# The embedding's product of a vision tower from high and low parts, the weights' low parts on GpSimd

## The chip, the cores and the metric

The kernel runs on one core of a Trainium2 chip. The metric is the device time of one execution in microseconds; a kernel's time is the median of its runs. The engines are PE (TensorE, with PEld its weight load), DVE (VectorE), ACT (ScalarE), POOL (GpSimd) and SP (SyncE, which here only issues transfers). They run side by side, each through its own queue in order, and wait for each other by semaphores.

## The reference, cut to what matters

64 images of 96 x 96 pixels with 3 channels are cut into 36 patches each; a learned projection, a class token and position embeddings make 37 tokens of width 256. Four residual layers follow: causal attention with 16 heads, a mixture of eight experts with the top one, a recurrent (Mamba 2) layer, and a mixture with the top two. The change touches the first step, and where the attention's weights are prepared:

```python
patches = patches.transpose(0, 2, 4, 1, 3, 5).reshape(Bc, nh * nw, PATCH_DIM)   # 768 values a patch
tokens = jnp.einsum('bnp,dp->bnd', patches, W) + b
tokens = jnp.concatenate([cls, tokens], axis=1)
h = tokens + pos_embedding
h = h + attention(layernorm(h), Wq, Wk, Wv, Wo, bo)
```

## The kernel before, in words

Tokens go in NT = 22 tiles of TT = 111 (three images). The whole kernel is a row of stages with a barrier between them; each stage has one program per engine. Inside a stage, `run` (line 44) unrolls a loop over the tiles as a software pipeline: a list of (lag, function) pairs, and in step t each function is called in the order of the list for tile t - lag. The first `head` steps are written out; the rest run in a hardware loop. `reused` (line 69) waits until a buffer's earlier user is through.

The stage `embed` (line 359) does this for tile i. SP loads the patches, already laid out as 6 chunks (KP) of 128 x 111, into one of NP = 4 buffers; a buffer is free when the product of the tile four before is done (`embedded`). TensorE's `project` multiplies each chunk by the chunk of the weights `tok_wT` (128 x 256) in float32 and sums in PSUM (`psE`, two buffers, free when VectorE's `add` has read them). One float32 product leaves two records in the trace. VectorE's `add` (L433) adds bias and position (`base`) into h, `statistics` (L234, L238) takes mean and variance, GpSimd's `inverse` (L245 and L248, two steps of one column each) makes 1/sqrt(variance + epsilon), VectorE's `normalise` (L282) makes ln_xn, TensorE's `turn` (L292) transposes it, and ScalarE's `keep` (L301) copies it into xT. The lags are 0 for product, add, statistics and inverse, 1 for normalise, 3 for turn and keep.

Beside this, attention's matrices Wq, Wk, Wv and Wo (128 x 2048 each) are loaded by transfers that ScalarE issues (`load_ahead`, in steps 0, 2, 4 and 6, each behind a wait for that step's product) and split: from step 13 on ScalarE rounds one matrix a step to fp32r (`highs`, L345), and VectorE subtracts that from the matrix (`lows`, L354). With both parts, a product in three fp32r products (high x high, high x low, low x high) comes near a float32 one; attention (L602) and the experts' second product (L1927) are made so. Attention's TensorE program waits for all low parts (`split.low_done`, line 591).

## Time and profile before

| | us |
|---|---|
| median of 3 runs | 1583.36 (1580.97 to 1584.52) |
| the profiled execution | 1579.21, its span 1577.4 |
| TensorE busy in the span | 1309.2 (83%) |
| VectorE, ScalarE, GpSimd busy | 925.5, 789.3, 463.4 |
| the embedding's product, TensorE busy | 62.7 |
| last step of the stage `embed` ends | 75.10 |

The trace has the start and the duration of every instruction, and for the idle time before it what ended that wait. The stage in question is the first 5% of the span, so the shares of the whole say little about it; its timeline and its windows are read instead. Waits are given behind an arrow: `[1.34 <-PE psE L412]` means that the engine sat idle for 1.34 us, until TensorE's line 412 had finished with psE.

### The profile page before, as it was taken

Reading aid. Unit: us, or ns where it says so; the run is one execution under the profiler, and the core shown is the slowest. Engines: PE = TensorE matmul, PEld = TensorE weight load, DVE = VectorE, ACT = ScalarE, POOL = GpSimd, SP = SyncE. Lnnn points to the kernel's source line nnn. Section 1 sums busy time; section 2 is a strip of 40 time slices with the busy share of each in tenths; the row PEclk is TensorE's granted clock in tenths of the full one; section 3 lists DMA queues with packets and bytes.
Section 4 is the critical chain, followed back from the end, with each engine's and each line's share of the span. In section 5 each row is a group of like instructions: output and inputs, shape, how many; then the busy total and the mean of one; then the engine's idle time right before and its main releaser. Section 6 shows DMA issues by size and latency. Waiting matters only on the chain. (4 is left out here: it accounts for less than half of the span.)

```text
span 1577.4 us, 30672 instructions
## 1 busy us (share of the span) xinstructions
PE 1309.2 (83%) x10198; PEld 1165.7 (74%) x10198; DVE 925.5 (59%) x1428; ACT 789.3 (50%) x1580; POOL 463.4 (29%) x547
## 2 busy tenths in 40 slices
PE   8899999999994399994648988888681699999990
PEld 6698888888883399994536666665481699999980
DVE  3636666656573455555556668676557255555555
ACT  1334444444441277882644544543250577887770
POOL 2400111111111122222255477575410222222224
PEclk9999999999997699997579999999985899999995
DMA  8300000000002345423000000000010512241226
GB/s 255 96 2 1 7 8 10 7 7 7 8 10 68 130 148 163 136 93 75 21 0 0 1 1 1 1 1 0 1 64 1 198 61 72 97 153 37 91 90 192
DMA packets 44673, 91.21 MB, mean 58 GB/s; under 512 B 10780, under 2 KB 31033, under 8 KB 39976
## 3 DMA queue, kind: packets, MB, share of 16 engines
q1 hardware_dynamic: 36008, 67.50, 13.4%
q0 software_dynamic: 6720, 18.36, 3.6%
q10 hardware_dynamic: 1856, 4.19, 0.7%
q8 instruction: 53, 0.87, 0.2%
q14 instruction: 36, 0.29, 0.1%
HBM read 189.51 MB, written 16.60 MB: 131 GB/s over the span
## 5 line engine op out<-in xcount | busy, mean ns | idle before, releaser
L1914 PE MATMUL ffn_ps<-ffn_xbT,ffn_w 128*128 128x128 f32 x2240 | 266.5, 278 | 2.2 <-DMA ffn_bias<-in_b 2.2
L1914 PEld LDWEIGHTS ffn_ps<-ffn_xbT,ffn_w 128*128 128x128 f32 x2240 | 260.5, 195 | 2.9 <-issue 2.7
L1980 DVE TENSOR_TENSOR ffn_hid_low<-ffn_hid,ffn_hid_high 128x1024 fp32r<-128x1024 f32 x70 | 85.8, 1226 | 206.7 <-ACT ffn_hid_high L1956 206.7
L1950 ACT ACTIVATE ffn_hid<-ffn_ps,ffn_bias 128x128 f32<-128x128 f32 x560 | 159.7, 369 | 93.8 <-PE ffn_ps L1914 93.8
L1985 DVE TENSOR_TENSOR ffn_w_low<-ffn_w,ffn_w_high 128x2048 fp32r<-128x2048 f32 x70 | 160.5, 2292 | 38.0 <-ACT ffn_w_high L1962 38.0
L1927 PE MATMUL ffn_ps<-ffn_w_high,ffn_hid_high 128*128 128x256 f32 x560 | 167.1, 298 | 13.4 <-issue 6.7
L1822 POOL DMA_INDIRECT ffn_y_rows<-ffn_yb,ffn_target x70 | 69.3, 990 | 346.0 <-DVE ffn_yb L1974 346.0
L1927 PE MATMUL ffn_ps<-ffn_w_low,ffn_hid_high 128*128 128x256 f32 x560 | 161.0, 288 | 0.0
L1927 PE MATMUL ffn_ps<-ffn_w_high,ffn_hid_low 128*128 128x256 f32 x560 | 160.9, 287 | 0.0
L1962 ACT ACTIVATE ffn_w_high<-ffn_w 128x2048 fp32r<-128x2048 f32 x70 | 133.2, 1902 | 0.0
L1927 PEld LDWEIGHTS ffn_ps<-ffn_w_high,ffn_hid_high 128*128 128x128 f32 x560 | 109.4, 195 | 19.4 <-issue 19.2
L1813 POOL DMA_INDIRECT ffn_xb<-ffn_x_rows,ffn_source x70 | 68.3, 976 | 150.3 <-POOLq L96 111.3
L1927 PEld LDWEIGHTS ffn_ps<-ffn_w_high,ffn_hid_low 128*128 128x128 f32 x560 | 110.0, 196 | 0.0
L1927 PEld LDWEIGHTS ffn_ps<-ffn_w_low,ffn_hid_high 128*128 128x128 f32 x560 | 109.9, 196 | 0.0
L569 POOL TENSOR_SCALAR attn_ra<-attn_mv 111x1 f32<-111x1 f32 x22 | 4.2, 192 | 324.2 <-DVE attn_mv L832 324.2
L736 ACT ACTIVATE pT<-psT 111x444 f32<-111x444 f32 x88 | 47.5, 540 | 81.8 <-PE psT L655 81.4
L789 DVE TENSOR_REDUCE top<-psS 111x8 f32<-111x888 f32 x44 | 47.6, 1083 | 67.4 <-PE psS L644 67.4
L725 ACT ACTIVATE qk<-psP 128x444 f32<-128x444 f32 x88 | 47.7, 542 | 63.8 <-PE psP L602 63.6
L1956 ACT ACTIVATE ffn_hid_high<-ffn_hid 128x1024 fp32r<-128x1024 f32 x70 | 74.1, 1059 | 2.2
L1258 POOL TENSOR_TENSOR m_R_high<-upto,dA_high 111x888 fp32r<-111x888 f32 x22 | 42.3, 1922 | 94.3 <-PE psSeg L1381 94.3
L1938 ACT ACTIVATE ffn_xbT<-ffn_psX 128x256 f32<-128x256 f32 x70 | 25.4, 363 | 87.6 <-PE ffn_psX L1901 87.6
L412 PE MATMUL psE<-tok_wT,patches 128*111 128x256 f32 x264 | 62.7, 390 | 7.9 <-DMA tok_wT<-in_tok_WT 4.8
(261 smaller groups left out, 3369.6 us busy)
## 6 DMA issues: line engine op xcount, KB each, us to landing
ffn_w<-in_W SPq DMA_DIRECT2D x140, 1024.0 KB
ffn_bias<-in_b SPq DMA_DIRECT2D x70, 128.0 KB
patches<-in_patchesT SPq DMA_DIRECT2D x22, 333.0 KB
ffn_yg<-ffn_y_rows SPq DMA_DIRECT2D x21, 288.0 KB, 4.0
ffn_x_rows<-attn_xr SPq DMA_DIRECT2D x22, 111.0 KB
ffn_x_rows<-ln_xn SPq DMA_DIRECT2D x22, 111.0 KB
out<-h SPq DMA_DIRECT2D x7, 288.0 KB
ffn_xb<-ffn_x_rows,ffn_source POOLq DMA_INDIRECT x70, 2.9
```

The lines of the kernel that those rows point to most:

```text
L412: mm = nc.tensor.matmul(psE[0:TT, k % 2, 0:D], patches[:, k, kc, :], wT[:, kc, :], start=kc == 0, stop=kc == KP - 1)
L725: nc.scalar.activation(qk[:, (k // 2) % 2, 2 * n:2 * n + 2, :], psP[:, qk_unit(t, n) % 2, 0:4 * TT].rearrange("p (c t) -> p c t", c=2), AC ...
L789: nc.vector.tensor_reduce(tv.rearrange("q (p j) -> q p j", p=2), src, AX.X, ALU.max)\
L1813: pool.indirect_dma_start(xb[:, b % 2, j, :], None, self.x_rows, bass.IndirectOffsetOnAxis(ap=self.source[:, at:at + 1], axis=0))\
L1822: pool.indirect_dma_start(self.y_rows, bass.IndirectOffsetOnAxis(ap=self.target[:, at:at + 1], axis=0), yb[:, d % 2, j, :], None).then_inc ...
L1914: mm = nc.tensor.matmul(ps1[:, (s * NU + u) % 4, q * BLOCK:(q + 1) * BLOCK], w1[:, s, kc, f * 128:(f + 1) * 128], xbT[:, s, kc, :], start= ...
L1927: mm = nc.tensor.matmul(ps2[:, (s * SUB + j) % 2, 0:D], x[:, s, f, j * 128:(j + 1) * 128], w[:, s, f, :], start=f + m == 0, stop=f == KF - ...
L1950: ins = nc.scalar.activation(hid[:, f, :], ps1[:, (s * NU + u) % 4, q * BLOCK:(q + 1) * BLOCK], ACT.Silu, bias=bias1[:, s, f:f + 1])
L1956: nc.scalar.activation(hidh[:, s, :, :], hid[:, :, :], ACT.Copy).then_inc(hid_high, 1)
L1962: nc.scalar.activation(w2h[:, s, :, :], w2[:, s, :, :], ACT.Copy).then_inc(w2_high, 1)
L1980: nc.vector.tensor_tensor(hidl[:, k % 2, :, :], hid[:, :, :], hidh[:, k % 2, :, :].bitcast(F32), ALU.subtract).then_inc(hid_low, 1)
L1985: nc.vector.tensor_tensor(w2l[:, k % 2, :, :], w2[:, k % 2, :, :], w2h[:, k % 2, :, :].bitcast(F32), ALU.subtract).then_inc(w2_low, 1)
```

## The change

The patches of each tile are split into a high part (`ph`, fp32r, ScalarE) and a low part (`pl`, VectorE's `patch_rest`), three buffers each, and the embedding's weights likewise once (in three parts). `project` makes 18 fp32r products a tile in place of 6 float32 ones. The pipeline's lags become: normalise 3, add, statistics and inverse 1, turn 4, keep 5, load_ahead 1; VectorE's order in a step is patch_rest, normalise, add, statistics. The matrices' high parts come one step earlier (SPLIT_AT = 12), and their low parts are made by GpSimd in eight halves of 1024 columns a lane, one in each of steps 13 to 20, behind `inverse`. All 22 steps are written out (HEAD = NT). Attention's TensorE program waits for eight halves.

```diff
@@ -355,6 +355,20 @@
                                                   ALU.subtract).then_inc(self.low_done, 1)
         return fn
 
+    def half_lows(self, pool, raw, at):
+
+        def fn(i, k):
+            if isinstance(i, int) and i in range(at, at + 2 * len(self.NAMES)):
+                n, half = divmod(i - at, 2)
+                w = self.NAMES[n]
+                mid = self.shape(w)[1] // 2
+                part = slice(half * mid, (half + 1) * mid)
+                pool.wait_ge(self.high_done, n + 1)
+                self.g["nc"].gpsimd.tensor_tensor(self.low[w][:, part], raw[w][:, part],
+                                                  self.high[w][:, part].bitcast(F32),
+                                                  ALU.subtract).then_inc(self.low_done, 1)
+        return fn
+
 
 def embed(g, small, weights, split):
 
@@ -364,11 +378,13 @@
         NP = 4
         raw = Loads(g, "qkv", c, [(n + "_raw", Split.shape(n), a[n].rearrange("(c p) n -> p c n", p=128))
                                   for n in Split.NAMES])
-        SPLIT_AT = 13
-        HEAD = SPLIT_AT + len(Split.NAMES) + 1
+        SPLIT_AT = 12
+        HEAD = NT
         raw_of = {w: raw[w + "_raw"] for w in Split.NAMES}
         wT = sb("tok_wT", [128, KP, D], c=c)
+        wTh, wTl = (sb("tok_wT_" + part, [128, KP, D], F32R, c=c) for part in ("high", "low"))
         patches = sb("patches", [128, NP, KP, TT], c=c)
+        ph, pl = (sb("patches_" + part, [128, 3, KP, TT], F32R, c=c) for part in ("high", "low"))
         base = sb("base", [128, D], c=c)
         pos = sb("pos", [128, D], c=c)
         psE = pb("psE", [128, 2, 512], c=c)
@@ -376,6 +392,8 @@
         WPARTS = 3
         wT_in = [sem(f"wT_in{j}", c) for j in range(WPARTS)]
         span = KP // WPARTS
+        patch_high, patch_low = (sem("patch_" + n, c) for n in ("high", "low"))
+        wT_high, wT_low = (sem("wT_" + n, c) for n in ("high", "low"))
         mhalf_set = sem("mhalf_set", c)
         base_done = sem("base_done", c)
         embedded = sem("embedded", c)
@@ -404,42 +422,56 @@
         @block.tensor
         def _(pe):
             def project(i, k):
-                pe.wait_ge(patches_in[k], (i - k) * (16 // NP) + 16)
+                pe.wait_ge(patch_low, i + 1)
                 reused(pe, h_done, i, 2)
                 for kc in range(KP):
                     if isinstance(i, int) and i == 0 and kc % span == 0:
-                        pe.wait_ge(wT_in[kc // span], 16)
-                    mm = nc.tensor.matmul(psE[0:TT, k % 2, 0:D], patches[:, k, kc, :], wT[:, kc, :],
-                                          start=kc == 0, stop=kc == KP - 1)
+                        pe.wait_ge(wT_low, kc // span + 1)
+                    for n, (p, w) in enumerate(((ph, wTh), (ph, wTl), (pl, wTh))):
+                        mm = nc.tensor.matmul(psE[0:TT, k % 2, 0:D], p[:, i % 3, kc, :], w[:, kc, :],
+                                              start=kc + n == 0, stop=kc == KP - 1 and n == 2)
                 mm.then_inc(embedded, 1)
             def turn(i, k):
                 if isinstance(i, int) and i == 0:
                     pe.wait_ge(loaded, 48)
                 ln.turn(pe, i, k)
-            run(pe, NT, NP, [(0, project), (3, turn)])
+            run(pe, NT, NP, [(0, project), (4, turn)], HEAD)
 
         @block.vector
         def _(dve):
             nc.vector.memset(g["mhalf"][:, :], -0.5).then_inc(mhalf_set, 1)
             nc.vector.memset(g["epsilon"][:, 0:1], 1e-5).then_inc(mhalf_set, 1)
             nc.vector.memset(g["epsilon"][:, 1:2], 1e-6).then_inc(mhalf_set, 1)
-            dve.wait_ge(loaded, 48)
-            nc.vector.tensor_tensor(base[0:TT, :], base[0:TT, :], pos[0:TT, :], ALU.add).then_inc(base_done, 1)
-            dve.wait_ge(base_done, 1)
-            nc.vector.tensor_copy(g["identb"][:, :], ident[:, :]).then_inc(base_done, 1)
+
+            def patch_rest(i, k):
+                dve.wait_ge(patch_high, i + 1)
+                nc.vector.tensor_tensor(pl[:, i % 3, :, :], patches[:, k, :, :],
+                                        ph[:, i % 3, :, :].bitcast(F32), ALU.subtract).then_inc(patch_low, 1)
+                if isinstance(i, int) and i == 0:
+                    for j in range(WPARTS):
+                        at = slice(j * span, (j + 1) * span)
+                        dve.wait_ge(wT_high, j + 1)
+                        nc.vector.tensor_tensor(wTl[:, at, :], wT[:, at, :], wTh[:, at, :].bitcast(F32),
+                                                ALU.subtract).then_inc(wT_low, 1)
+                    dve.wait_ge(loaded, 48)
+                    nc.vector.tensor_tensor(base[0:TT, :], base[0:TT, :], pos[0:TT, :], ALU.add)\
+                        .then_inc(base_done, 1)
+                    dve.wait_ge(base_done, 1)
+                    nc.vector.tensor_copy(g["identb"][:, :], ident[:, :]).then_inc(base_done, 1)
 
             def add(i, k):
                 dve.wait_ge(embedded, i + 1)
                 nc.vector.tensor_tensor(h[0:TT, i, :], psE[0:TT, k % 2, 0:D], base[0:TT, :],
                                         ALU.add).then_inc(h_done, 1)
-            run(dve, NT, NP, [(0, add), (0, lambda i, k: ln.statistics(dve, i, k, h_done)),
-                              (1, lambda i, k: ln.normalise(dve, i, k)), (0, split.lows(dve, raw_of, SPLIT_AT))],
-                HEAD)
+            run(dve, NT, NP, [(0, patch_rest), (3, lambda i, k: ln.normalise(dve, i, k)), (1, add),
+                              (1, lambda i, k: ln.statistics(dve, i, k, h_done))], HEAD)
 
         @block.gpsimd
         def _(pool):
             pool.wait_ge(mhalf_set, 3)
-            run(pool, NT, NP, [(0, lambda i, k: ln.inverse(pool, i, k))])
+
+            run(pool, NT, NP, [(1, lambda i, k: ln.inverse(pool, i, k)),
+                               (0, split.half_lows(pool, raw_of, SPLIT_AT + 1))], HEAD)
 
         @block.scalar
         def _(act):
@@ -452,7 +484,17 @@
             def matrices(i, k):
                 if isinstance(i, int) and i == SPLIT_AT:
                     raw.wait(act)
-            run(act, NT, NP, [(3, lambda i, k: ln.keep(act, i, k)), (0, load_ahead), (0, matrices),
+
+            def patch_highs(i, k):
+                act.wait_ge(patches_in[k], (i - k) * (16 // NP) + 16)
+                reused(act, embedded, i, 3)
+                nc.scalar.activation(ph[:, i % 3, :, :], patches[:, k, :, :], ACT.Copy).then_inc(patch_high, 1)
+                if isinstance(i, int) and i == 0:
+                    for j in range(WPARTS):
+                        at = slice(j * span, (j + 1) * span)
+                        act.wait_ge(wT_in[j], 16)
+                        nc.scalar.activation(wTh[:, at, :], wT[:, at, :], ACT.Copy).then_inc(wT_high, 1)
+            run(act, NT, NP, [(0, patch_highs), (5, lambda i, k: ln.keep(act, i, k)), (1, load_ahead), (0, matrices),
                               (0, split.highs(raw_of, SPLIT_AT))], HEAD)
 
 
@@ -588,7 +630,7 @@
             g["small"].wait(pe)
             pe.wait_ge(mask_done, 1)
 
-            pe.wait_ge(split.low_done, len(Split.NAMES))
+            pe.wait_ge(split.low_done, 2 * len(Split.NAMES))
 
             def free_unit(u):
                 if not (isinstance(u, int) and u < 2):
```

## Rows read from the trace of the kernel before

**Rows 1.** The page's costliest groups: line, engine, shapes, count, busy us, mean ns, idle before.

```profile
L412 PE MATMUL psE<-tok_wT,patches 128*111 128x256 f32 x264 | 62.7, 390 | 7.9 <-DMA tok_wT<-in_tok_WT 4.8
```

**Rows 2.** Windows: length, busy and count of PE, PEld, DVE, ACT, POOL; clock, DMA share, GB/s.

```profile
30.50:44.40 13.90, 13.90 (x71) 11.34 (x70) 6.88 (x20) 1.79 (x5) 4.23 (x10) 1.00 0.66 202
...
77.80:84.70 6.90, 6.55 (x33) 6.58 (x34) 0.00 (x0) 1.08 (x2) 1.68 (x3) 0.54 0.01 2
```

**Rows 3.** Timeline (start us, duration us, engine, line, step) of one steady tile.

```profile
39.06 2.75 PE L412 MATMUL psE<-tok_wT,patches 128*111 128x256 f32 x12
39.07 0.42 DVE L433 TENSOR_TENSOR h<-psE,base 111x256 f32<-111x256 f32 x1 [1.34 <-PE psE L412]
...
40.11 0.41 DVE L282 TENSOR_SCALAR ln_xn<-h,ln_mv,ln_rstd 111x256 f32<-111x256 f32 x1
40.33 0.23 POOL L245 TENSOR_TENSOR ln_rstd<-ln_mv,epsilon 111x1 f32<-111x1 f32 x1 [1.93 <-DVE ln_mv L238]
40.64 0.55 POOL L248 TENSOR_TENSOR ln_rstd<-ln_rstd,mhalf 111x1 f32<-111x1 f32 x1
...
41.66 0.35 PE L292 MATMUL ln_psT<-ident,ln_xn 111*128 111x111 f32 x2
...
41.85 2.75 PE L412 MATMUL psE<-tok_wT,patches 128*111 128x256 f32 x12
...
42.05 0.36 ACT L301 ACTIVATE xT<-ln_psT 128x222 f32<-128x222 f32 x1 [2.43 <-PE ln_psT L292]
```

**Rows 4.** Timeline of TensorE over its first four products.

```profile
4.83 4.91 PE L412 MATMUL psE<-tok_wT,patches 128*111 128x256 f32 x12 [4.83 <-DMA tok_wT<-in_tok_WT]
...
11.52 8.02 PE L412 MATMUL psE<-tok_wT,patches 128*111 128x256 f32 x36 [1.77 <-DMA patches<-in_patchesT]
```

**Rows 5.** Prices: groups of the page, the timeline of an FFN product, GpSimd's nearest line.

```profile
L1980 DVE TENSOR_TENSOR ffn_hid_low<-ffn_hid,ffn_hid_high 128x1024 fp32r<-128x1024 f32 x70 | 85.8, 1226 | 206.7 <-ACT ffn_hid_high L1956 206.7
...
L1962 ACT ACTIVATE ffn_w_high<-ffn_w 128x2048 fp32r<-128x2048 f32 x70 | 133.2, 1902 | 0.0
...
L1956 ACT ACTIVATE ffn_hid_high<-ffn_hid 128x1024 fp32r<-128x1024 f32 x70 | 74.1, 1059 | 2.2
...
550.66 0.28 PE L1927 MATMUL ffn_ps<-ffn_w_low,ffn_hid_high 128*128 128x256 f32 x1
...
551.62 0.28 PE L1927 MATMUL ffn_ps<-ffn_w_high,ffn_hid_high 128*128 128x256 f32 x1
...
L1086 POOL TENSOR_TENSOR wx_low<-wx_raw,wx_high x1: 3419/3419/3419, 781.7 to 781.7; 128x1536 fp32r<-128x1536 f32 x1
```

**Rows 6.** Timeline of the matrices' split, and of the stage's end.

```profile
53.27 2.43 POOL L245 TENSOR_TENSOR ln_rstd<-ln_mv,epsilon 111x1 f32<-111x1 f32 x1 [3.71 <-DVE ln_mv L238]
53.37 2.28 DVE L354 TENSOR_TENSOR Wk_low<-Wk_raw,Wk_high 128x2048 fp32r<-128x2048 f32 x1
...
71.67 0.42 DVE L433 TENSOR_TENSOR h<-psE,base 111x256 f32<-111x256 f32 x1 [1.34 <-PE psE L412]
...
74.74 0.36 ACT L301 ACTIVATE xT<-ln_psT 128x222 f32<-128x222 f32 x1 [0.76 <-PE ln_psT L292]
```

**Rows 7.** Timeline of VectorE beside GpSimd in the recurrent stage.

```profile
825.85 0.62 DVE L1528 TENSOR_TENSOR m_W<-m_W,m_G 111x444 f32<-111x444 f32 x1 [0.80 <-ACT m_W L1465]
...
826.53 1.67 POOL L1258 TENSOR_TENSOR m_R_high<-upto,dA_high 111x888 fp32r<-111x888 f32 x1 [6.76 <-PE psSeg L1381]
827.06 1.62 DVE L1528 TENSOR_TENSOR m_W<-m_W,m_G 111x444 f32<-111x444 f32 x1 [0.59 <-ACT m_W L1465]
...
828.16 2.05 POOL L1258 TENSOR_TENSOR m_R_low<-upto,dA_low 111x888 fp32r<-111x888 f32 x1
...
880.58 1.67 POOL L1258 TENSOR_TENSOR m_R_high<-upto,dA_high 111x888 fp32r<-111x888 f32 x1
880.65 1.75 DVE L1561 TENSOR_SCALAR m_nrm<-m_y,m_mv,m_rs 111x256 f32<-111x256 f32 x1 [3.11 <-POOL m_rs L1277]
```

## The prediction

> **What bounds the kernel now.** The change touches the first stage only (patch embedding and first layer norm, up to 75.1 us, where ScalarE's last copy ends [rows 6]), so everything is read there. First the page: TensorE's product of the embedding is 264 records of one line [rows 1], that is 22 tiles x 6 chunks x 2 records for each float32 product. Then the table of windows: in 30.5 to 44.4 us TensorE is busy 13.90 of 13.90 us at granted clock 1.00 while VectorE has 6.88, ScalarE 1.79 and GpSimd 4.23, and the DMA queues share 0.66 [rows 2]. Then the timeline of one step: product at 39.06, the next at 41.85, period 2.79 us; the turn (two transposes) starts at 41.66 [rows 3]. So 12 records take 41.66 - 39.06 = 2.60 us (0.217 each) and the turn 0.19. TensorE sets the pace; VectorE needs some 1.5 us a step. At the ends it differs. The first product takes 4.91 us for its 12 records where a steady one takes 2.75, and the second waits for its patches until 11.52 [rows 4]. At steps 14 to 17 VectorE makes four low parts of 2.28 us [rows 6], which stretch the steps. And behind the stage's end, in the window of 77.8 to 84.7 us where attention's first products run, the granted clock averages 0.54, near the lower of its two levels (1.2 of 2.4 GHz) [rows 2].
>
> I call S(t) the start of TensorE's product t. In the trace S(1) = 11.52 and S(11) = 39.06 [rows 3, 4].
>
> **Part 1: the product from three fp32r products.** Per tile 18 matmuls take the place of 12 records. Eight fp32r matmuls with 256 moving columns stand 551.62 - 550.66 = 0.96 us apart in the FFN [rows 5], 0.12 each, so 18 take 2.16 us. With the turn a step of TensorE is 2.35 us, 0.44 under the 2.79 of now.
>
> **Part 2: the splitting, per tile.** The high part is 666 elements a lane on ScalarE: between 1.059 us for 1024 and 1.902 for 2048 the slope is 0.823 ns, so 1.059 - 358 x 0.000823 = 0.76 us. The low part on VectorE: 1.226 for 1024 [rows 5] and 2.28 for 2048 [rows 6], slope 1.03 ns, so 1.226 - 0.37 = 0.85 us. VectorE's step: low 0.85, normalise 0.41, and add, statistics and aggregate 1.04 from start to start (39.07 to 40.11) [rows 3]: 2.3. Just under TensorE's 2.35. The other loop: patch_highs(t+1) stands on ScalarE behind keep(t-4), which waits for the turn behind product t-1. From the start of a product: 2.16, turn and latency 0.39 (41.66 to 42.05), keep 0.36, high 0.76, low 0.85, two handovers 0.1 [rows 3, 5] = 4.6 us for two steps, 2.3 each: also just under. I cost the splitting at nothing here, because TensorE's 2.35 covers both loops, by only 0.05; if either cover fails by 0.1 a step, it costs 1 us over 10 steps. GpSimd's pair of small steps takes 40.33 to 41.19 [rows 3], 0.85, and fits. Patches: load t waits for product t-4 as before, but must land within 5.3 us of its issue instead of some 8; the DMA share of 0.66 [rows 2] makes this likely, with 0 to 2 us at risk while the four 1 MB weight loads run. These are now issued one step later on ScalarE, behind a wait for the same product, 0.4 us of its queue each; they are needed only at step 12.
>
> **Part 3: the head.** Patch 0 and the first weights are there at 4.83 [rows 4]. Now high 0.76, three weight highs (512 elements, 0.64 each), lows 0.85 and 3 x 0.69 come first: product 0 can start at 4.83 + 0.76 + 0.03 + 0.85 + 0.69 = 7.1. Its records ran at twice the steady time in the trace; 18 at 0.216 instead of 0.12 give 3.9, end 11.2. The patches of tile 1 landed by 11.52, then 0.76 + 0.85 + 0.1: S(1) = 13.2, 1.7 us later. VectorE's base and its identity copy, queued between the weight lows and patch_rest(1), fall into that gap. The steps S(1) to S(4) have no turn behind them: 3 x 2.16, then 7 x 2.35: S(11) = 13.2 + 6.5 + 16.5 = 36.2, against 39.06: **2.9 us gained**. That TensorE is at its lower clock again for the first product behind a gap is bounded by 0 and 1.7 us (one product at 0.216).
>
> **Part 4: the matrices' split.** ScalarE's four highs (1.90 each) now come at steps 12 to 15. patch_highs(13) waits behind keep(7) and the first high, and no slack covers that. Times from S(11) = 0: turn(7) done 2.55, keep, high until 4.7, patch high until 5.4, low until 6.2: S(13) = 6.3, not 4.7. In the same way S(14) could be 9.0, S(15) 12.6, S(16) 15.3.
> The low halves are the larger matter. Eight subtractions of 1024 elements on GpSimd, one in each of steps 13 to 20. The nearest row is 3.42 us for 1536 [rows 5]; in proportion 2.28, I take 2.25 (bounds 2.1 and 2.5). GpSimd's own step is then 0.85 + 2.25 = 3.1 us. But VectorE and GpSimd exclude each other. In the recurrent stage a VectorE product of two SBUF operands takes 0.62 us alone; begun at 827.06, while GpSimd runs from 826.53 to 828.20, it takes 1.62, to 828.68. GpSimd's next step, 1.67 alone, then takes 2.05: VectorE, already waiting, went first. A normalise, 0.41 alone [rows 3], takes 1.75 when GpSimd started 0.07 us ahead of it [rows 7]. And the lock works the other way too: GpSimd's small add took 2.43 us beside Wk_low [rows 6]. The new patch_rest reads two SBUF operands, normalise is the one shown. add reads PSUM; I leave it out.
> So from step 14 on these run one after another: patch_rest 0.85, normalise 0.33, GpSimd's pair 0.85, the half 2.25 = **4.28 us a step**. The half starts just as VectorE has finished add and statistics, and the next patch_rest, for which product t+2 waits, stands behind it. TensorE's 2.35 is hidden in it. First half: statistics(12) are through at 7.7, the pair 8.5; patch_rest(14) and normalise go first, until 9.7. Eight halves and seven times 2.03 between them: 9.7 + 18.0 + 14.2 = 41.9. Behind the last half normalise(19) waits, 0.35, and behind it add(21) at 42.25. From there the tail is that of now, 71.67 to 75.10 = 3.43 [rows 6]. End: 45.7 from S(11). In the trace it is 75.10 - 39.06 = 36.0. **9.7 us lost**, of which the four VectorE lows that go away are already credited.
>
> A rule of the Trainium skill can be set beside this (SBUF — State Buffer, section "Who interferes with whom"): a VectorE instruction with at most one SBUF input and outside the 2-port modes does not contend. Counted so for normalise, a step would lose 0.33 and the sum 2.6 us; the row with 1.75 us speaks against it here. The same skill (GPSIMD Engine Reference, on choosing the engine) has two-input work about 2x slower than on VectorE; an estimate from that is 2 x 1.226 = 2.45 us for a half, 1.6 us more over eight, inside my bounds.
>
> **Sum.** -2.9 + 9.7 = +6.8 us. On the profiled execution (span 1577.4, 1579.21 with what lies around it) that is 1586.0. The median shown is 1583.36, 4.2 above that execution, so I forecast 1590.0 as the median.
>
> **Rivals.**
> A. *The lock does not bite* (for instance because the halves fall into VectorE's waits for TensorE). Then GpSimd's 3.1 a step alone sets the pace: first half from 8.5, pair(19) done 8.5 + 7 x 3.1 = 30.2, pairs (20), (21) by 34.0, last normalise, turn and copy 1.3: end 35.3 instead of 36.0. Sum -2.9 - 0.7 = -3.6 us, 1579.8: faster. For it: VectorE is free more than half of a step. Against: the half begins with the end of the pair, and the rows show every overlap turned into waiting. It decides from the point at which a GpSimd step falls under 3.4 us (6.8 / 8 = 0.85 less than 4.28).
> B. *The clock.* TensorE is busy 2.35 of 4.28 us in the split, and the clock that was granted behind the stage's end was the lower one for 6.8 us. If the low stretch doubles, or one falls into the first products too, it costs half of 6.8 = 3.4 us, twice 6.8: 1593.4 to 1597. For it: the first product's 4.91 us, the 0.54 of the window. Against: the pause at 9.7 to 11.5 lowered nothing.
> C. *The change doesn't do what it says:* with patches as weights the fp32r products go at 0.216 like the records of now. 18 x 0.216 + 0.19 = 4.08 a step, 10 steps x 1.73 = 17 us more up to S(11), hidden behind the split: 1607. Against: 0.12 is seen in all its FFN rows at the full clock.
> D. *Partial locks:* GpSimd's step between 3.5 and 4.0 us, as when some halves slip into a gap: 8 x 0.3 to 8 x 0.8 less, +0.5 to +4.5 us, 1584 to 1588.
>
> **How the numbers follow.** Forecast 0.55; its own range takes in the half's bounds (8 x -0.15 and 8 x +0.25), the head's clock (up to 1.7), patches landing late (up to 2) and the median's spread of some 2: 1587 to 1595. The others: A 0.15; B 0.13; C 0.03; D 0.14. A measurement of this kernel tells about 0.2% (3.2 us) from no change. Faster by more: over half of A, 0.10. Slower by more: most of the forecast, B, C and half of D, 0.70. Within: 0.20. The range runs from A's 1579.8, a little rounded, to B's 1597: 1580 to 1597.
>
> **What would show it.** In the profile after: products 0.12 us apart from step 1 on and S(11) near 36; periods of 2.35 before step 12 and of about 4.3 from 15 to 21; some patch_rest of 1 to 3 us instead of 0.85, with a GpSimd half ending where they end; the halves themselves 2.25 long or stretched by patch_rest plus normalise; the last copy near 82. Wrong if patch_rest stays 0.85 everywhere while the halves run, if the periods there are 3.1 or less, or if the attention stage, in which nothing changed, differs by more than its clock does.

## The result, and the profile after

The median after the change is 1590.49 us (16 runs, 1585.84 to 1598.88), that of before in the same comparison 1584.03 us (16 runs, 1578.10 to 1588.17). The ratio is 1.0046 [1.0032, 1.0061]: some 7 us slower. The forecast was 1590.0 us. The profiled execution after took 1591.56 us.

The page of the kernel after, its span, four engines and the granted clock in 40 slices:

```profile
span 1589.8 us, 30949 instructions
...
PE 1304.6 (82%) x10330; PEld 1170.9 (74%) x10330; DVE 948.5 (60%) x1449; ACT 805.4 (51%) x1605; POOL 476.2 (30%) x555
...
PEclk9989999999998599998568999999985799999995
```

TensorE's busy time is 4.6 us less than before's 1309.2 and the others' is more, so the program does what it says. Where the time went stands in the stage's groups (line, engine, operation, shapes, count; busy, mean ns; idle time before them and its releasers), here of the first 88 us of the kernel after:

```profile
L431 PE MATMUL psE<-tok_wT_high,patches_high 128*111 128x256 f32 x132 | 41.1, 311 | 24.1 <-DVE patches_low L448 17.5 <-DVE tok_wT_low L454 6.4
L448 DVE TENSOR_TENSOR patches_low<-patches,patches_high 128x666 fp32r<-128x666 f32 x22 | 27.1, 1232 | 13.2 <-ACT patches_high L491 13.1
L491 ACT ACTIVATE patches_high<-patches 128x666 fp32r<-128x666 f32 x22 | 16.5, 755 | 16.7 <-DMA patches<-in_patchesT 10.6 <-PE psE L431 5.8 <-issue 0.2
```

TensorE, which set the pace before [rows 2, 3], now waits 17.5 us for low patches; VectorE in turn waits 13.1 us for high ones, and ScalarE 10.6 us for the transfers. The low patches average 1232 ns where one alone takes 850. The windows of the kernel after (first product at a lower clock; steady part; matrices' split; one product in it; attention's first products; columns as in [rows 2]):

```profile
14.20:17.60 3.40, 3.40 (x20) 3.40 (x19) 1.21 (x3) 0.27 (x1) 1.22 (x2) 0.57 0.72 278
20.00:42.00 22.00, 20.23 (x164) 19.05 (x163) 17.36 (x42) 9.01 (x16) 7.82 (x17) 1.00 0.84 273
49.60:83.00 33.40, 21.99 (x167) 20.74 (x165) 29.24 (x41) 11.23 (x19) 27.35 (x24) 0.95 0.32 82
62.00:65.40 3.40, 3.40 (x19) 3.40 (x19) 2.00 (x5) 0.00 (x0) 2.24 (x3) 0.57 0.02 5
85.90:96.10 10.20, 6.71 (x33) 6.40 (x33) 0.39 (x1) 1.44 (x3) 3.35 (x4) 0.52 0.01 2
```

In the split TensorE is busy 66% of the time, VectorE 88% and GpSimd 82%. A part of both is waiting for the other that is recorded as work, as the timeline shows (start, duration, engine, line). Of the kernel after: product 1, the first late patches, S(12) to S(13), the first half with the first stretched low patch, the pair of rows that bind S(16), two steps near the end of the split, and the stage's last copy:

```profile
13.75 0.55 PE L431 MATMUL psE<-tok_wT_high,patches_high 128*111 128x256 f32 x1 [3.26 <-DVE patches_low L448]
...
17.46 0.28 PE L431 MATMUL psE<-tok_wT_high,patches_high 128*111 128x256 f32 x1
17.58 0.29 PE L431 MATMUL psE<-tok_wT_low,patches_high 128*111 128x256 f32 x1
...
39.45 0.76 ACT L491 ACTIVATE patches_high<-patches 128x666 fp32r<-128x666 f32 x1 [1.68 <-DMA patches<-in_patchesT]
...
47.50 0.37 PE L431 MATMUL psE<-tok_wT_high,patches_high 128*111 128x256 f32 x1 [1.45 <-DVE patches_low L448]
...
49.13 0.55 POOL L248 TENSOR_TENSOR ln_rstd<-ln_rstd,mhalf 111x1 f32<-111x1 f32 x1
49.29 3.42 DVE L448 TENSOR_TENSOR patches_low<-patches,patches_high 128x666 fp32r<-128x666 f32 x1 [0.51 <-ACT patches_high L491]
49.65 2.35 POOL L367 TENSOR_TENSOR Wq_low<-Wq_raw,Wq_high 128x1024 fp32r<-128x1024 f32 x1
...
55.37 0.36 ACT L301 ACTIVATE xT<-ln_psT 128x222 f32<-128x222 f32 x1 [2.45 <-PE ln_psT L292]
55.62 1.91 ACT L345 ACTIVATE Wo_high<-Wo_raw 128x2048 fp32r<-128x2048 f32 x1
57.43 0.74 ACT L491 ACTIVATE patches_high<-patches 128x666 fp32r<-128x666 f32 x1
...
58.20 3.47 DVE L448 TENSOR_TENSOR patches_low<-patches,patches_high 128x666 fp32r<-128x666 f32 x1 [1.92 <-ACT patches_high L491]
...
76.85 2.38 POOL L367 TENSOR_TENSOR Wo_low<-Wo_raw,Wo_high 128x1024 fp32r<-128x1024 f32 x1
77.39 2.54 DVE L448 TENSOR_TENSOR patches_low<-patches,patches_high 128x666 fp32r<-128x666 f32 x1
79.19 0.80 POOL L245 TENSOR_TENSOR ln_rstd<-ln_mv,epsilon 111x1 f32<-111x1 f32 x1
79.86 0.40 DVE L282 TENSOR_SCALAR ln_xn<-h,ln_mv,ln_rstd 111x256 f32<-111x256 f32 x1
80.06 0.60 POOL L248 TENSOR_TENSOR ln_rstd<-ln_rstd,mhalf 111x1 f32<-111x1 f32 x1
80.64 2.38 POOL L367 TENSOR_TENSOR Wo_low<-Wo_raw,Wo_high 128x1024 fp32r<-128x1024 f32 x1
...
86.37 0.35 ACT L301 ACTIVATE xT<-ln_psT 128x222 f32<-128x222 f32 x1 [0.98 <-PE ln_psT L292]
```

The stage ends at 86.72 where [rows 6] ended at 75.10, 11.6 us later. The first normalised tile of attention (attn_xc) comes at 171.4 instead of 159.9 and its last at 501.3 instead of 489.9, 11.5 and 11.4 later: in this pair of executions all of it was lost in the first stage. The half at 49.65 ends at 52.00; the low patches of tile 14, ready at 49.29, end at 52.71, 0.71 behind it. Where the split is steady, the starts of the halves are 3.79 apart: 2.34 for the half, 0.87 until L248, 0.58 until the next half.

### The profile page after: what moved, and what is told of

The parts are those of the page before. It is cut to its first block and busy times, and to the rows that moved or that the text cites. A ratio compares the mean times of both kernels' runs of the same rounds, so it can differ in the third digit from the quotient of the medians.

```text
span 1589.8 us, 30949 instructions
## 1 busy us (share of the span) xinstructions
PE 1304.6 (82%) x10330; PEld 1170.9 (74%) x10330; DVE 948.5 (60%) x1449; ACT 805.4 (51%) x1605; POOL 476.2 (30%) x555
## 3 DMA queue, kind: packets, MB, share of 16 engines
q1 hardware_dynamic: 36008, 67.50, 13.4%
## 5 line engine op out<-in xcount | busy, mean ns | idle before, releaser
L1300 POOL TENSOR_TENSOR m_R_high<-upto,dA_high 111x888 fp32r<-111x888 f32 x22 | 38.3, 1739 | 99.6 <-PE psSeg L1423 99.6
L1550 DVE SCALAR_TENSOR_TENSOR m_xbc<-m_raw,conv_w,m_xbc 128x444 f32<-128x444 f32 (+1 forms) x108 | 64.6, 669 | 5.8 <-ACT m_xbc L1463 5.8
```

The costliest lines, as they stand in the source:

```text
L1550: nc.vector.scalar_tensor_tensor(out=dst, in0=raw[:, ch, 0:images, tap:tap + TOK], scalar=conv_w[:, ch, tap:tap + 1], in1=dst, op0=ALU.mul ...
```

## The experiments

The theory (T) at the outset: VectorE's low patches and normalise and GpSimd's half exclude each other, and this loses what the shorter product gains. The rivals: (R1) transfers or late patches, (R2) GpSimd's own time for a half, whatever VectorE does, (R3) ScalarE's order, where a keep stands in front of the highs, (R4) something behind the stage, the clock above all. All times are of one profiled execution each; "rest" is the span behind the stage's end.

| kernel | S(11) | S(11) to end | stage end | rest | median | ratio to before |
|---|---|---|---|---|---|---|
| before | 39.06 | 36.0 | 75.10 | 1502.3 | 1584.03 | 1 |
| before, again | 41.42 | 36.0 | 77.46 | 1511.3 | one run, 1590.66 | |
| after | 41.15 | 45.6 | 86.72 | 1503.1 | 1590.49 | 1.0046 [1.0032, 1.0061] |
| after, again | 40.75 | 44.4 | 85.14 | 1505.8 | one run, 1592.69 | |
| dve_lows | 40.33 | 38.6 | 78.96 | 1504.6 | 1588.94 | 1.0038 [1.0021, 1.0055] |
| early_free | 39.37 | 45.6 | 84.92 | 1503.2 | 1588.86 | 1.0034 [1.0016, 1.0052] |
| both | 39.15 | 38.6 | 77.75 | 1503.8 | 1585.25 | 1.0016 [0.9999, 1.0033] |
| keep_late | 41.1 | 39.7 | 80.84 | 1502.9 | 1586.39 | 1.0020 [1.0005, 1.0035] |
| write_only | 38.89 | 34.4 | 73.27 | 1508.1 | 1583.64 | 0.9998 [0.9974, 1.0022] |
| before_halves | 42.7 | 37.6 | 80.26 | 1506.7 | 1584.98 | 1.0013 [0.9993, 1.0032] |
| quarters | 37.02 | 31.4 | 68.44 | 1505.5 | 1575.46 | 0.9956 [0.9937, 0.9974] |
| quarters, again | 37.18 | 31.5 | 68.68 | 1509.9 | 1576.77 | 0.9949 [0.9932, 0.9967] |
| whole_lows | 35.46 | 36.8 | 72.28 | 1506.7 | 1581.36 | 0.9985 [0.9966, 1.0004] |
| quarters_gp | 38.1 | 39.3 | 77.43 | 1509.8 | 1586.85 | 1.0012 [0.9994, 1.0030] |

**The matrices' low parts back on VectorE** (dve_lows), alone out of the change:

```diff
             run(dve, NT, NP, [(0, patch_rest), (3, lambda i, k: ln.normalise(dve, i, k)), (1, add),
-                              (1, lambda i, k: ln.statistics(dve, i, k, h_done))], HEAD)
+                              (1, lambda i, k: ln.statistics(dve, i, k, h_done)),
+                              (0, split.lows(dve, raw_of, SPLIT_AT + 1))], HEAD)
...
-            run(pool, NT, NP, [(1, lambda i, k: ln.inverse(pool, i, k)),
-                               (0, split.half_lows(pool, raw_of, SPLIT_AT + 1))], HEAD)
+            run(pool, NT, NP, [(1, lambda i, k: ln.inverse(pool, i, k))], HEAD)
```

> The changed kernel with one part undone: the matrices' low parts are made by VectorE again, four whole ones in steps 13 to 16, and GpSimd has only its pair of small steps. Theory (lock): the stretch from S(11) to the stage's last copy, 45.6 us in the changed kernel, holds eight times some 2 us in which VectorE's patch_rest or normalise stands behind a GpSimd half. With VectorE's lows (2.2 us each, beside ScalarE's highs of 1.9) it should fall to 37 to 40 us, patch_rest be 0.85 everywhere, and the kernel be 6 to 8 us faster than the changed one, near 1.000 of the one before. Rival (ScalarE's highs and late patches make the loss): the stretch stays at 44 or more and the time within 2 us of the changed kernel.

The stage ended at 78.96, 7.8 us before the kernel after, 7.0 of them behind S(11), where 38.6 us are inside the 37 to 40 expected. The timeline of dve_lows, one step with a whole low part:

```profile
60.71 2.26 DVE L354 TENSOR_TENSOR Wo_low<-Wo_raw,Wo_high 128x2048 fp32r<-128x2048 f32 x1
62.88 0.85 DVE L448 TENSOR_TENSOR patches_low<-patches,patches_high 128x666 fp32r<-128x666 f32 x1
...
60.87 2.15 POOL L245 TENSOR_TENSOR ln_rstd<-ln_mv,epsilon 111x1 f32<-111x1 f32 x1 [1.01 <-DVE ln_mv L238]
63.09 1.04 POOL L248 TENSOR_TENSOR ln_rstd<-ln_rstd,mhalf 111x1 f32<-111x1 f32 x1
```

All 22 low patches now take 820 to 854 ns (after: up to 3469), and the locked-out one is GpSimd, whose two small steps take 2.15 and 1.04 us, where nobody on the path waits for them. Four steps of 4.27 us replace the eight long ones. So GpSimd's halves cost the stage. Whether by the lock or by their own length this run can't tell, as both are gone in it. The median followed by 1.5 us only, where 6 to 8 were expected; I come back to this.

**Patches requested earlier** (early_free): the buffer is given free by patch_rest instead of by the product.

```diff
             def load(i, k):
-                reused(sp, embedded, i, NP)
+                reused(sp, patch_low, i, NP)
```

> The changed kernel, but SP issues load t when patch_rest(t-4) is through (patch_low) and not when product t-4 is (embedded), 1 to 3 us earlier. Theory A (latency: loads are issued too late for the shorter steps): ScalarE's waits for patches, 10.6 us in all of which some 4 lie at steps 6 to 11, go, S(11) falls from 41.2 to 38 and the stage's end by 3 us. Theory B (bandwidth: patches and the four 1 MB loads fill the queues in 20 to 42 us, DMA share 0.84): the waits move but stay, S(11) falls by under 1 us. The stretch behind S(11) stays at 45 to 46 us in both.

S(11) fell from 41.15 to 39.37 (38 was expected), though the same bytes pass beside the same 1 MB loads. The lists of waits of the first 88 us (line, what it waited for: total us, times, longest), of the kernel after and of early_free:

```profile
ACT patches_high L491 <- DMA patches<-in_patchesT: 10.6, 6, 4.5
```

```profile
ACT patches_high L491 <- DMA patches<-in_patchesT: 6.3, 2, 4.6
```

The four waits of 0.5 to 1.7 us in steps 5 to 11 are gone; the two of the head remain. It was the lead of the request, not the bandwidth. The stretch behind S(11) didn't change (45.6).

**Both edits** (both):

> The two edits tried singly, together: VectorE makes the matrices' low parts again, and SP issues load t behind patch_rest(t-4). If the two causes add: S(11) = 39.4 as with the early loads, the stretch behind it 38.6 as with VectorE's lows, stage's end at 78.0 us, 1 to 3 us over the kernel before (ratio 1.001 to 1.003). If instead the late patches and the lock cover each other, the end stays at 79 or more.

The end at 77.75 is within 0.7 of 77.1, which is 86.72 less the two single effects (7.8 and 1.8). The median is 1.0016 of before: with both, the new product is worth about nothing against before, since dve_lows' split costs 2.6 us more than that of before (38.6 to 36.0) and S(11) is no earlier than 39.06.

**GpSimd writes but doesn't read** (write_only). Each half is replaced by two memsets of 1024 columns, 0.95 us each; it leaves out the low parts of Wq, Wk, Wv and Wo.

```diff
                 pool.wait_ge(self.high_done, n + 1)
-                self.g["nc"].gpsimd.tensor_tensor(self.low[w][:, part], raw[w][:, part],
-                                                  self.high[w][:, part].bitcast(F32),
-                                                  ALU.subtract).then_inc(self.low_done, 1)
+                pool.wait_ge(self.filled, i - at)
+                self.g["nc"].gpsimd.memset(self.filler[:, :], 0.0).then_inc(self.filled, 1)
+                self.g["nc"].gpsimd.memset(self.low[w][:, part].bitcast(F32), 0.0).then_inc(self.low_done, 1)
```

> The changed kernel with GpSimd's eight halves replaced by two memsets of 1024 columns each, one to a scratch buffer and one of zeros to the low part; the matrices' low parts are therefore left out of the product. GpSimd's time in a step stays roughly as it was (estimate 1 to 2.4 us for the two), but it reads nothing. Theory (lock on the reads of two SBUF operands): patch_rest stays at 0.85 beside them and the stretch behind S(11) falls from 45.6 to 37 to 40 us. Rival (any GpSimd step holds VectorE up, or GpSimd's busy time alone sets the pace): patch_rest is still stretched by up to the memset's length, and with memsets of 2 us or more the stretch stays above 42.

The timeline of write_only in the split:

```profile
58.42 0.95 POOL L371 MEMSET Wk_low<- 128x1024 f32 x1
...
57.94 0.85 DVE L450 TENSOR_TENSOR patches_low<-patches,patches_high 128x666 fp32r<-128x666 f32 x1
58.71 0.80 DVE L282 TENSOR_SCALAR ln_xn<-h,ln_mv,ln_rstd 111x256 f32<-111x256 f32 x1
...
61.03 0.95 POOL L371 MEMSET Wv_low<- 128x1024 f32 x1
...
60.44 0.82 DVE L450 TENSOR_TENSOR patches_low<-patches,patches_high 128x666 fp32r<-128x666 f32 x1
61.17 0.95 DVE L282 TENSOR_SCALAR ln_xn<-h,ln_mv,ln_rstd 111x256 f32<-111x256 f32 x1
```

GpSimd is occupied for 2.61 us a step, a little under the 3.1 with halves, and from S(16) on the products follow at 2.33 to 2.61 (before that came two steps of 2.70 and one of 3.67). The stage ends at 73.27, 13.4 us before the kernel after; 2.3 of these were there by S(11), which the edit doesn't touch, and 11.2 came behind it. That speaks against R2 and for T: what stretches the low patches is that GpSimd reads SBUF. All 22 stay at 0.82 to 0.85 us beside the memsets, while normalise, with one operand of this size, goes from 0.41 to between 0.68 and 0.95 there (1.55 and 1.67 once each). The two memsets occupy GpSimd for 1.81 us from start to start where a half takes 2.34; this 0.53 a step by itself explains up to 8 x 0.53 = 4.2 of the 11.2 us.

This is how the Trainium skill has it (SBUF — State Buffer, "Who interferes with whom"): a VectorE instruction with two SBUF inputs contends with a GpSimd instruction that reads SBUF and not with one that only writes it, and tensor_scalar can enter a mode with two ports, in which it contends with GpSimd. The trace agrees with the first by the low patches' 0.82 to 0.85 us. The prediction had set only the section's sentence on one SBUF input against normalise; that normalise is held up beside memsets too fits the sentence on the two-port mode, but no run shows which mode it ran in.

**The kernel before, with halves on GpSimd** (before_halves): one part of the change alone, without the fp32r product. The same half_lows as in the change, and

```diff
-                              (1, lambda i, k: ln.normalise(dve, i, k)), (0, split.lows(dve, raw_of, SPLIT_AT))],
-                HEAD)
+                              (1, lambda i, k: ln.normalise(dve, i, k))], HEAD)
...
-            run(pool, NT, NP, [(0, lambda i, k: ln.inverse(pool, i, k))])
+            run(pool, NT, NP, [(0, lambda i, k: ln.inverse(pool, i, k)),
+                               (0, split.half_lows(pool, raw_of, SPLIT_AT))], NT)
```

> The kernel before with one part of the change alone: float32 products, lag 1 for normalise, but the matrices' low parts by GpSimd in eight halves in steps 13 to 20. Theory (lock): only normalise contends here. A half begins with the end of the pair, the normalise of that tile stands behind it, and a step is pair 0.85 + half 2.35 + normalise 0.4 = 3.6 us instead of 2.79; eight of them cost 6.5 us, the four VectorE lows that go give back 1.9: 4 to 5 us slower than before (1.003). Rival (no lock, GpSimd's own 3.2 a step): 1.4 us slower, no difference that can be measured.

Timeline of before_halves in the split:

```profile
66.43 2.19 DVE L282 TENSOR_SCALAR ln_xn<-h,ln_mv,ln_rstd 111x256 f32<-111x256 f32 x1
...
66.13 2.35 POOL L367 TENSOR_TENSOR Wv_low<-Wv_raw,Wv_high 128x1024 fp32r<-128x1024 f32 x1
68.44 0.24 POOL L245 TENSOR_TENSOR ln_rstd<-ln_mv,epsilon 111x1 f32<-111x1 f32 x1
68.75 0.55 POOL L248 TENSOR_TENSOR ln_rstd<-ln_rstd,mhalf 111x1 f32<-111x1 f32 x1
69.27 2.35 POOL L367 TENSOR_TENSOR Wv_low<-Wv_raw,Wv_high 128x1024 fp32r<-128x1024 f32 x1
```

The normalises beside the first three halves take 1.11, 1.48 and 1.86 us and those beside the other five 2.19 to 2.21, instead of the 0.41 of [rows 3]. Yet the halves start 3.14 to 3.16 apart, GpSimd's own 2.35 + 0.24 + 0.55, not the 3.6 expected: normalise finishes beside L245 and nothing is added. So of the 3.79 in the kernel after, 3.1 are GpSimd's own time and some 0.65 the lock with patch_rest. From S(11) to the end it is 37.6 us, 1.6 more than before. The rest of the 5.2 us by which the stage ended later was there by S(11), in the head, which the edit doesn't touch. So one locked VectorE step of 0.4 us a tile costs little; with the 0.85 of patch_rest in front of it the split gets longer.

**A keep one step later** (keep_late). The rows at 55.37 to 58.20 of the kernel after show R3: keep waits 2.45 us for a turn, Wo_high and the high patches stand behind it, VectorE waits 1.92 us for these, and is then overtaken by a half. The edit is one number, 5 to 6:

```diff
-            run(act, NT, NP, [(0, patch_highs), (5, lambda i, k: ln.keep(act, i, k)), (1, load_ahead), (0, matrices),
+            run(act, NT, NP, [(0, patch_highs), (6, lambda i, k: ln.keep(act, i, k)), (1, load_ahead), (0, matrices),
```

> The changed kernel with keep at lag 6 instead of 5, one number. In every profile so far the step from S(12) to S(13) took 4.01 us: patch_highs(13) stands behind keep(7), which waits for TensorE, and the first matrix high. Theory (that order costs 1.6 us once and nothing else): the 4.01 falls to 2.4 to 2.9, and the stage ends 1 to 2 us sooner, as the first GpSimd half starts sooner; the halves' stretch of some 3.8 to 4.4 us a step stays. Rival (ScalarE's chain, not the lock, sets the whole stretch): the periods of steps 14 to 21 fall to 3.1 or less and the end comes 6 us or more sooner.

The stage ended 5.9 us earlier, three times what I had expected. S(12) to S(13) fell from 4.01 to 2.32. The timeline of keep_late:

```profile
56.05 2.38 POOL L367 TENSOR_TENSOR Wk_low<-Wk_raw,Wk_high 128x1024 fp32r<-128x1024 f32 x1
...
59.84 2.37 POOL L367 TENSOR_TENSOR Wk_low<-Wk_raw,Wk_high 128x1024 fp32r<-128x1024 f32 x1
...
63.62 2.37 POOL L367 TENSOR_TENSOR Wv_low<-Wv_raw,Wv_high 128x1024 fp32r<-128x1024 f32 x1
...
56.59 2.54 DVE L448 TENSOR_TENSOR patches_low<-patches,patches_high 128x666 fp32r<-128x666 f32 x1
...
60.39 2.53 DVE L448 TENSOR_TENSOR patches_low<-patches,patches_high 128x666 fp32r<-128x666 f32 x1
```

Each half starts 3.79 us after the one before, all eight (48.45 to 74.98 = 26.53 us). In the kernel after the seven distances were 5.83, 3.14, 5.83, 3.60, 5.00, 3.80, 3.79, together 30.99. Of the 5.9 us, 1.2 are the first half's earlier start and 4.5 the distances. T and R3 thus both hold: the lock with GpSimd's own time sets 3.79 a step, ScalarE's order added 0.64 to that on average. The two work on each other. From S(11) to the end the kernel before takes 36.0 us; it is 34.4 with the order as it is and a GpSimd that doesn't read (write_only), 39.7 with the reading halves and keep one step later (keep_late), and 45.6 with the order as it is and the reading halves. So 5.9 of the 9.6 us that the split lost went with that one number.

**A version that beats both** (quarters). From these readings: both, keep at lag 6; normalise on ScalarE (function Identity with scale and bias, the bias from two more small steps of GpSimd); bias, position and identity loaded behind tile 1's patches; each matrix with its own load; and VectorE makes the low parts in 16 quarters of 512 columns, one in each of the steps 5 to 20 (the text below has them one step earlier), the highs in steps 4, 8, 12 and 16.

```diff
-            if isinstance(i, int) and i in range(at, at + len(self.NAMES)):
-                w = self.NAMES[i - at]
-                dve.wait_ge(self.high_done, i - at + 1)
+            if isinstance(i, int) and i in range(at, at + 16):
+                n, part = divmod(i - at, 4)
+                w = self.NAMES[n]
+                dve.wait_ge(self.high_done, n + 1)
...
-            run(dve, NT, NP, [(0, patch_rest), (3, lambda i, k: ln.normalise(dve, i, k)), (1, add),
-                              (1, lambda i, k: ln.statistics(dve, i, k, h_done))], HEAD)
+            run(dve, NT, NP, [(0, patch_rest), (1, add),
+                              (1, lambda i, k: ln.statistics(dve, i, k, h_done)),
+                              (0, split.lows(dve, raw_of, SPLIT_AT + 1))], HEAD)
```

> A version meant to beat both: the product from high and low parts is kept; loads behind patch_rest(t-4); the bias, position and identity loads behind the patches of tile 1; keep at lag 6, so that ScalarE no longer waits for the turn of the step before; normalise by ScalarE (GpSimd makes -mean x rstd with two more small steps), so VectorE's step is 0.85 + 1.04; the matrices' highs at steps 4, 8, 12, 16 and their lows by VectorE in 16 quarters of 0.69 us in steps 4 to 19, 2.4 us a step. If TensorE's 2.35 then sets the pace through the stage: S(1) 12.7, S(11) 37 to 38, end 65 to 67 us, 8 to 10 us before the kernel before (ratio 0.994 to 0.995). If the small GpSimd steps, now four and held up by VectorE's two-operand steps, or ScalarE's order bind, periods of 2.7 to 3.0 and an end at 72 to 76: no difference.

A window of quarters over the split:

```profile
30.00:66.00 36.00, 34.93 (x282) 32.98 (x281) 31.82 (x70) 25.98 (x47) 27.19 (x59) 1.00 0.51 145
```

TensorE is busy 97% again and the clock is at its full level throughout; the periods alternate between 2.36 and 2.56. The stage ends at 68.44, 1.4 us later than the latest expected, while S(11) = 37.02 is as expected. The ratio is 0.9956 [0.9937, 0.9974], and in the second comparison:

> The version with quarters once more, unchanged, to have its interval from more runs: ratio 0.994 to 0.997 to the kernel before, stage end 67 to 70 us.

0.9949 [0.9932, 0.9967], with the stage's end at 68.68.

Two variants tell what the placing of the low parts does; what each of the other edits gives wasn't tried singly. With whole low parts in steps 13 to 16 (whole_lows; highs in 12 to 15, one load for all):

> The version with quarters (stage end 68.4 us), but the matrices split as in the kernel before: ScalarE's highs at steps 12 to 15 and VectorE's four whole lows at steps 13 to 16. Theory (a VectorE step cannot run ahead of TensorE's products, so what one step has too much is lost): four steps of 1.9 + 2.2 = 4.1 us instead of 2.4, end 6 to 7 us later, at 74 to 76 us, close to the kernel before (ratio 0.999 to 1.001). Rival (only VectorE's sum of work counts, and its slack of 0.4 us in each of the other 18 steps takes it up): end within 2 us of the quarters' 68.4.

The end was 72.28, 3.8 us later, where 6 to 7 were expected; S(11) was 1.6 earlier. Four periods of 3.95 cost 5.4 us more than sixteen quarters of 0.66. And with the same quarters on GpSimd (quarters_gp; `gpsimd` for `vector`, called from GpSimd's list):

> The version with quarters, but the 16 quarters (512 elements) are made by GpSimd in steps 5 to 20. Theory (lock): a GpSimd step is four small ones of together 1.3 us (now 2.0 with their waits) and 1.2 for the quarter, and patch_rest 0.85 excludes it: 3.3 us a step instead of 2.46 in 16 steps, the stage ends 12 to 14 us later, at 80 to 82; patch_rest is stretched to up to 2 us. Rival (GpSimd's own 2.5 us a step, no lock): end within 2 us of 68.4.

Timeline of quarters_gp:

```profile
49.87 1.30 POOL L374 TENSOR_TENSOR Wv_low<-Wv_raw,Wv_high 128x512 fp32r<-128x512 f32 x1
...
50.38 1.49 DVE L470 TENSOR_TENSOR patches_low<-patches,patches_high 128x666 fp32r<-128x666 f32 x1
```

The end was 77.43, 9.0 us later than with VectorE's quarters. With everything else the same, the choice of the engine alone costs 9.0 us of the stage and a ratio of 1.0012 instead of about 0.995. The expected 12 to 14 us were too many: low patches that meet a quarter take 1.37 to 2.01 us there, not the 2.5 to 3.5 beside a half, and a part of that is hidden beside TensorE's 2.35. Nor is the lock all of the 9.0: only 6 of the 22 low patches were stretched. ScalarE's normalise, which waits for GpSimd's four small steps behind each quarter, waited 20.0 us in all instead of 7.3, and the next high patches stand behind it. One product, at S(13), fell to the lower clock as well and took 3.66 us.

**How far one execution repeats.** The kernels of before and after once more, unchanged:

> The kernel before, unchanged, to see how far the stage moves from one execution to the next. In the pair of profiles the stage's end moved by 11.6 us, but the medians by 6.5. Theory (the stage is steady, the rest of the span moves by several us from one execution to the next with the clock): the last copy of the stage ends at 75 to 76 us again, and the span differs from 1577.4 only behind it. Rival (the profile of before showed a short stage): the stage ends at 78 us or later.

> The changed kernel, unchanged, for the same reason. Theory (steady stage): last copy at 86 to 87 us again, S(11) near 41. Rival (the profile after showed a long stage, with patches late by chance): the last copy at 82 to 84 us and fewer waits of ScalarE for patches.

From S(11) on they repeat, to 1.2 us: 36.0 and 36.0 before, 45.6 and 44.4 after. The head of before doesn't: product 1, from 12.19 until its add at 16.75, took 4.6 us in the second execution where it had taken 2.9 (11.52 to 14.40), and S(11) came at 41.42 instead of 39.06. So the end at 77.46 missed the 75 to 76 expected. And the rest behind the stage, where nothing differs between before and after, is 1502.3 in one execution of the kernel before and 1511.3 in the other. The mean stage of after is 9.6 us longer (85.93 to 76.28). The medians show 6.5, the ratio 7.3. Over the table the medians follow the stage's end (68.6 to 85.9 us gives 1576.1 to 1590.5), but single kernels stand up to 4 us off that line, dve_lows and write_only above it the most. Of dve_lows the profiled execution (1585.37) was also the quickest of its 12. R4 isn't supported as a cause of the loss: first and last attn_xc were both late by the stage's amount, and while the low stretch of the clock at attention's start is 10.2 us in the kernel after against 6.9 [rows 2], TensorE's work in it is about the same, 6.7 us against 6.55. What makes the rest differ by up to 9 us between executions of one kernel stays open, and with it the 2 to 3 us between the stage and the medians.

## Why the prediction came out as it did

**The total and the sign** were met: 1590.49 to a forecast of 1590.0. The mechanism behind the sign, VectorE held up by GpSimd in the split, is confirmed. That the total came within 0.5 us is luck. The stage was to end 6.8 us later and ended 11.6 later in the first pair of executions and 9.6 in the mean of both pairs, because the gain of 2.9 us in the head never came; the medians then moved by only 6.5, which no run explains. Within Part 4, too, two errors stood against each other.

**Part 1** holds: neighbouring fp32r matmuls start 0.12 us apart (17.46, 17.58), and steps without a wait took 2.33 to 2.37 us. Rival C fell with it.

**Part 2 and Part 3, S(11) = 36.2, failed.** S(1) = 13.2 was met by 13.75 and 13.2 (product 0 was to end at 11.2, where 7.1 and 3.9 make 11.0; nothing else used it). From there 23.0 us were forecast to S(11), and 27.4 and 27.6 measured. Two terms had been costed at nothing, though both had bounds. Product 1 ran at the lower clock, 3.71 instead of 2.16 us: 1.5 us. And "0 to 2 us at risk" from patches landing late were some 2 to 3: the four waits at steps 5, 8, 9 and 10 made those steps 2.68 to 3.23 us long, together 2.6 us over 4 x 2.35. early_free shows the cause, which the text had named and not priced: the buffer of tile t-4 is given back by the product, and the shorter product leaves the same transfer less time. So the 2.9 us gained became 0.7 lost over the two pairs of profiles (40.95 against 40.24), and 2.1 lost on the first pair.

**Part 4** was right in the sum and wrong in its working. S(13) = S(11) + 6.3 was measured as 6.35, the half as 2.34 to 2.39 (2.25 taken, 2.5 the bound), and S(11) to the end as 45.6 and 44.4 (45.7 forecast, 9.7 lost; mean loss 9.0). But **4.28 us a step** is not what the lock makes, and the first half didn't start at 9.7 behind patch_rest(14) but at 8.5 ahead of it. The step's sum put patch_rest, normalise, GpSimd's pair and the half one after another. In the rows L245 begins beside the end of patch_rest and L248 beside normalise, which leaves 3.79, as all of keep_late's steps show. What made it 4.43 on average (30.99 / 7) was ScalarE's order, which the text had used for S(13) to S(16) and then left out of the halves' sum. It isn't hidden: when patch_rest comes late it meets the next half. So 0.49 a step too much and 0.64 too little stood in one number, and the 7 x 0.15 us that were missing stood against the 1.2 of the early first half. "VectorE, already waiting, went first" was read from one row of the recurrent stage [rows 7]; at 49.29 and 58.20 the half went first, at 77.39 VectorE. (The kernel before makes its four low parts in steps 13 to 16, not 14 to 17; no sum used that.)

**The rivals.** A (no lock) is refuted by the stretched low patches; write_only shows about what it would have been, 34.4 us from S(11) against A's 35.3, with GpSimd steps of 2.6 us where A took 3.1. B was half there: two products fell to the lower level, worth 1.5 and about 1.4 us, both inside the stage's account; the longer low stretch behind the stage held no more of TensorE's work than before. D describes the steady steps best (3.79 lies in its 3.5 to 4.0); the time came out slower than D all the same, because of ScalarE's order and the head. The result lies in the range and on the side that had 0.70.

**On the profile.** Of the expected signs there came periods of 2.35 in steps without a wait, low patches of 2.5 to 3.5 us (four of the eight in steps 14 to 21) and halves hardly stretched. The even periods of about 4.3 didn't come: the products from S(14) on follow at 2.3 to 6.6 us. The last copy ended at 86.72 rather than near 82, which is the 5 us of S(11).

## What to carry to other kernels

GpSimd may look idle and still not be free, as its pieces hold VectorE up: before work goes from VectorE to GpSimd, list VectorE's steps in that stretch of the kinds that were held up here (two SBUF operands, and the float32 normalise), and reckon that each may have to wait for the whole piece. Small pieces of the work on the busy engine, one into each step's slack, did better here than any offload: 0.66 us sixteen times cost less than 2.3 us four times, and the stage was 9 us shorter than with the same pieces on GpSimd. And when a step is made shorter, work out anew the lead of every transfer and the order on the queue in between; one lag of a copy was worth 5.9 us and one semaphore 1.8.

## What was not expected of the hardware

- A waiting VectorE instruction can be passed by GpSimd's next one: low patches ready at 49.29, while GpSimd's L248 ran from 49.13 to 49.68, ended 0.71 us behind the half that began at 49.65. At 77.39, where they waited for a half already running, they ended before GpSimd's next small step did. What decides wasn't tried.
- VectorE's normalise with a single 256 column float32 operand is held up beside GpSimd's memsets too (from 0.41 to 0.95 us and, twice, more), where the low patches with two operands are not.
- One 1 MB load took 10.4 us to land in the kernel after and 6.6 in that of before, with a DMA share of 0.84 in 20 to 42 us against 0.79. Yet an earlier request was enough for the patches beside it: in early_free they landed in time.
